# Two-layer token mixer: half of the head sums of the layer-1 attention move from TensorE to VectorE

### What is the reference?

```python
qkv = jnp.einsum('bnm,fm->bnf', x, Wqkv).reshape(b, n, 16, -1)   # q, k, v of 8 each
scores = jnp.einsum('bnhd,bngd->bnhg', q, k) / 8.0
attn = jax.nn.softmax(scores, axis=-1)
out = jnp.einsum('bnhg,bngd->bnhd', attn, v).reshape(b, n, -1)
s = jnp.einsum('bni,mi->bnm', out, Wproj) + bproj
# beside it, on the same tokens: 8 dense experts of three 128x128 layers, weighted by the top-2 gate
x = x + s * silu(ffn)
```

### What does the change do?

For tiles 1 and 3 of each block, VectorE reduces the 128x2048 weighted values over g into a 128x128 tile (`osum`), and TensorE transposes that once. Tiles 0 and 2 are summed as before. VectorE's new operations stand after `less_maxima(i, 0)` (tile 3 of the block before) and at the end of the block's program, after `less_maxima(i, 3)` (tile 1). TensorE's transpose of tile 3 stands one expert's first step later than the sum did, and that of tile 1 stands after `qkv1(i + 1, 1 - p, 0)` instead of ahead of `project(i - 1)`.

```diff
+        osum = [part(P) for _ in range(2)]
...
+        b_ov = signal("b_ov", 2)
...
+            def sum_heads(i, t):
+                dve.wait_ge(b_av.sem, b_av.at(i, t + 1))
+                v.tensor_reduce(osum[t // 2], av[1].rearrange("p (g c) -> p c g", g=H), X, ALU.add).then_inc(b_ov.sem, 1)
...  VectorE, layer1
                 maxima(i, 0)
                 less_maxima(i, 0)
+                if not first:
+                    sum_heads(i - 1, 3)
 
                 product(i, 1)
...
                 less_maxima(i, 3)
+                sum_heads(i, 1)
...  VectorE, after the last block
             inverses(NB - 1)
+            sum_heads(NB - 1, 3)
             heads_out(NB - 1)
...  TensorE
+            def transpose_sum(i, t):
+                pe.wait_ge(b_ov.sem, b_ov.at(i, t // 2 + 1))
+                nc.tensor.transpose(banks[7][:, t * P:(t + 1) * P], osum[t // 2], ident[:, :]).then_inc(b_os.sem, 1)
...
                 expert_step(i, p, 0, first)
-                if not first:
-                    sum_heads(i - 1, 3)
                 hidden_step(i, p, 1)
                 if not first:
                     inverses_T(i - 1)
+                    transpose_sum(i - 1, 3)
                 weights_T(i, p, first)
...
                 expert_step(i, p, 4)
-                sum_heads(i, 1)
                 if not first:
                     project(i - 1)
                 expert_step(i, p, 5)
                 if not last:
                     pe.wait_ge(xt_in[1 - p], loads * 16)
                     qkv1(i + 1, 1 - p, 0)
+                transpose_sum(i, 1)
                 expert_step(i, p, 6)
                 sum_heads(i, 2)
...  TensorE, after the last block
             out1(NB - 1, E - 1, last=True)
-            sum_heads(NB - 1, 3)
             inverses_T(NB - 1)
+            transpose_sum(NB - 1, 3)
             project(NB - 1)
```

### What does the profiler show before the change?

One profiled execution on the slowest core, in us unless ns is written; L12 is line 12 of the kernel. 1 busy time (PEld: TensorE's weight loads), 2 busy tenths in 40 slices (PEclk: granted clock), 3 DMA queues, 4 the chain that ended last, 5 costly groups with the idle time before them and its releaser, 6 DMA issues.

```text
span 1158.9 us, 21346 instructions
## 1 busy us (share of the span) xinstructions
PE 1032.3 (89%) x6348; PEld 804.5 (69%) x6349; DVE 812.3 (70%) x1382; ACT 662.6 (57%) x1681; POOL 647.5 (56%) x407
## 2 busy tenths in 40 slices
PE   0769999799999999738799999999999999999995
PEld 0435555699999999728566666766667666677664
DVE  6837776566666666488688767787777977778771
ACT  1336666344444444337477777677777777777673
POOL 0164554122222222242097877888877988779784
PEclk9879999899999999955699999999999999999997
DMA  9940000011111111150000000000000000000000
GB/s 253 231 144 25 27 27 19 15 40 35 36 36 33 33 32 34 33 149 1 0 10 1 19 19 18 18 0 18 18 18 18 0 18 18 18 18 0 19 10 18
DMA packets 58942, 42.92 MB, mean 37 GB/s; under 512 B 4872, under 2 KB 52370, under 8 KB 58912
## 3 DMA queue, kind: packets, MB, share of 16 engines
q1 hardware_dynamic: 54560, 34.12, 11.8%
q0 software_dynamic: 4352, 8.43, 2.3%
HBM read 20.97 MB, written 17.90 MB: 34 GB/s over the span
## 4 chain that ended last, share of the span: by engine, by line
PE 63%; POOL 12%; issue 10%; DVE 7%; ACT 4%; DMA 2%; SPq 1%; POOLq 0%; DVEq 0%; ACTq 0%
PE bank L1319 11%; PE bank L1279 11%; PE bank L1290 11%; PE bank L1213 7%; PE bank L1365 7%; POOL work L473 7%; POOL work L487 4%; PE bank L1233 4%; PE bank L1234 4%; PE bank L1343 2%; PE bank L1208 2%; ACT work L651 1%; PE bank L1380 1%; DVE work L992 1%; ACT work L625 1%
## 5 line engine op out<-in xcount | busy, mean ns | idle before, releaser
L473 POOL TENSOR_TENSOR work<-work 128x2048 f32<-128x2048 f32 x64 | 260.2, 4066 | 57.9 <-ACT work L672 57.9
L487 POOL TENSOR_TENSOR work<-work 128x512 f32<-128x512 f32 x128 | 169.8, 1326 | 39.8 <-ACT work L651 38.6
L458 POOL DMA_INDIRECT gs<-work x72 | 70.4, 978 | 200.6 <-DVE work L939 196.4
L1213 PEld LDWEIGHTS bank<-l_sb,work 128*128 128x128 f32 x1024 | 133.8, 192 | 55.0 <-issue 54.5
L1009 DVE TENSOR_TENSOR work<-bank,work 128x2048 f32<-128x2048 f32 x64 | 146.2, 2284 | 19.7 <-ACT work L678 19.7
L651 ACT ACTIVATE work<-bank,work 128x128 f32<-128x128 f32 x512 | 145.7, 365 | 24.7 <-PE bank L1213 24.7
L644 ACT ACTIVATE wm<-bank,cols_sb 128x512 f32<-128x512 f32 x128 | 88.0, 687 | 104.5 <-PE bank L1319 101.6
L1013 DVE TENSOR_REDUCE work<-work 128x256 f32<-128x2048 f32 x64 | 145.5, 2273 | 0.0
L1365 PE MATMUL bank<-ident,work 128*128 128x128 f32 x1024 | 125.7, 277 | 21.9 <-POOL work L473 20.5
L1279 PE MATMUL bank<-work 128*128 128x128 f32 x1152 | 141.4, 276 | 0.0
L1319 PE MATMUL bank<-work,l_sb 128*128 128x512 f32 x256 | 134.6, 608 | 6.3 <-ACT wm L644 6.3
(11 more groups left out here) (170 smaller groups left out, 1655.7 us busy)
## 6 DMA issues: line engine op xcount, KB each, us to landing
xs<-work SPq DMA_DIRECT2D x8, 580.5 KB, 12.9
work<-xs SPq DMA_DIRECT2D x72, 64.5 KB
x_all<-in_x SPq DMA_DIRECT2D x8, 512.0 KB, 7.3
wts<-gs SPq DMA_DIRECT2D x8, 512.0 KB, 7.2
work<-wts SPq DMA_DIRECT2D x16, 256.0 KB, 2.3
out<-work SPq DMA_DIRECT2D x16, 256.0 KB, 2.3
wts<-in_w1b SPq DMA_DIRECT2D x1, 2322.0 KB, 18.0
l_sb<-in_l SPq DMA_DIRECT2D x3, 512.0 KB
```

Source lines behind the costliest of these rows:

```text
L458: nc.gpsimd.indirect_dma_start(gs, bass.IndirectOffsetOnAxis(xsb[u][:, P:RW].bitcast(i32), 0), gout[u], None, bounds_check=ntok - 1, oob_i ...
L473: nc.gpsimd.tensor_tensor(av[t % 2].rearrange("p (g h d) -> p g h d", g=H, h=H), a_b, v_b, ALU.mult).then_inc(b_av.sem, 1)
L487: nc.gpsimd.tensor_tensor(y[p], y[p], ysc[e % 2], ALU.add).then_inc(b_ya.sem, 1)
L1213: last = mm(dst[:, j * P:(j + 1) * P], src[:, j * P:(j + 1) * P], rhs, start=True, stop=True)
```

### What were the times without the change?

| what | value |
|---|---|
| time, median of 3 (lowest to highest) | 1158.29 us (1155.43 to 1158.63) |
| profiled execution's own time | 1160.68 us |
| span of its profile | 1158.9 us |
| TensorE busy (PE) | 1032.3 us, 89% |
| VectorE busy (DVE) | 812.3 us, 70% |
| ScalarE busy (ACT) | 662.6 us, 57% |
| GpSimd busy (POOL) | 647.5 us, 56% |
| transposes of `sum_heads` (L1365, PE) | 125.7 us for 1024 |
| 900 to 1000 us, busy of 100: PE, DVE, ACT, POOL | 95.97, 79.18, 72.12, 85.18 |

### What happened to the run time?

Run time went up by 7.6%.

| run | median us (lowest to highest) | ratio to the kernel before (95% interval) |
|---|---|---|
| kernel before | 1158.46 (1155.43 to 1158.67) | 1 |
| changed kernel | 1245.49 (1244.54 to 1247.34) | 1.0760 (1.0737 to 1.0782) |

The changed kernel is slower by 87 us. The profiled execution took 1246.16 us, its span is 1244.3 us.

A forecast was written before the change was run, and what follows sets the result against it. TensorE was taken to bound layer 1, standing still about 4.7 us a block for tile 1's transpose; 1.25 us more per block, 20 us over 16 blocks, gave 1178 us, plus 16 us for the clock 1194 us, range 1170 to 1222.

The forecast's parts named there:

- That totals do not decide: Per block, busy totals would give TensorE some 3.6 us; the places of the operations in the programs decide otherwise.
- The cycle: Block from first denominator to the next: 21.5 + 13.7 + 1.5 + 0.2 = 36.9 to 37.0 us, 1.25 us more than before.
- The reduction: VectorE's two new reductions per block, each taken to cost like the 2.27 us one over 2048 elements.
- The clock: Behind TensorE's 4.7 us stop, granted clock may fall to 0.50: 1 us per block on average, 16 us in all.
- The second meeting: TensorE's transpose of tile 3 behind VectorE's other reduction: the forecast gave no wait there.
- The way to the other side: VectorE's chain shortens, less_maxima no longer beside GpSimd's products: no stop, block 32.1 us, about 1102 us; chance of faster 0.07.

### Why was the prediction right in its direction and too small in its size?

**Main cause.** The kernel became slower because TensorE's program has the one transpose of tile 1 at a place that VectorE's program reaches last: TensorE stood still there for 6.09 us in every block, more than the 3.5 us a block that the removed transposes saved. With the same work on every engine and only this transpose moved behind the last expert step (and GpSimd's wait that hung on it moved to the reduction) the kernel took 1185.8 us instead of 1245.5; with tile 1's sum left on TensorE it took 1152.2 us, 0.8% faster than before; with tile 1's sum alone moved to VectorE, 1265.4 us. The length of VectorE's reductions comes second: with that transpose moved and the reductions made short by reading neighbouring elements (the wrong ones for the result, so this only measures the time) the kernel took 1111.0 us.

**That totals do not decide: right.** The prediction said that busy time would promise a gain of 3.6 us a block and that the order takes it away. VectorE, at 84% busy after the change, was not the limit by its amount of work: with half of the added work (tile 1 alone) the time rose.

**The cycle: right in kind.** It was forecast as VectorE's run from the first denominators to the end of its block, then TensorE's run to expert 0's last layer, then the next denominators: 21.5 + 13.7 + 1.5 + 0.2, 36.9 to 37.0 us, and 1 us more on average was allowed for the clock, so 38.0 us. The trace has the same chain with 40.97 us. The 3.0 us between them are:

- *The reduction, mis-sized: 1.2 us.* The step that failed was "two reductions, each like the 2.27 us one over 2048 elements". They read 16 elements that lie 512 bytes apart, and took 3.59 to 3.78 us. Read over neighbouring elements, the order of the programs left as it was, they took 2.27 us, and the kernel 1222.9 us. VectorE's part of the cycle was so 22.7 us (904.24 to 926.93) and not 21.5. A row of an operation with the same count of elements is no row of the same operation when the access pattern differs; none before had this stride. The Trainium skill, "Advanced Engine Details and Errata", section "SBUF Cachelines", says that SBUF has lines of 16 bytes and that an access to another line each time pays a penalty; the trace agrees that the spread reads take longer, 3.6 against 2.27 us, while no run here tells the length of a line.
- *The clock, mis-sized: 0.6 us.* It was put at 1 us a block on average, as an estimate. TensorE's granted clock fell to 0.50 (1.2 GHz) in each of the eight stops looked at, and cost 1.6 us behind the stop that ended at 926.98. With 40 transposes of the identity put into the stop, the clock stayed at 1.00 and the kernel took 1225.5 us, 1.5 us a block less. The Trainium skill, "TensorE: Matmul & The Clock Gate", section "HAM oscillation — how this bites in real kernels", tells of a kernel in which a wait in every turn of the loop lets each turn start at the low clock; the trace shows the same here, 0.50 behind the stop in each of the eight blocks.
- *The second meeting, left out: 0.9 us.* Tile 3's transpose was taken to cost nothing. It came 0.9 us later than TensorE's own work would have had it: 0.2 us went in a wait just ahead of it, for the inverse denominators that ScalarE wrote only from 940.16 on, and the rest in the wait for VectorE's reduction, which could not begin before GpSimd's product ended at 938.11 and then took until 941.90. With tile 3's sum alone moved to VectorE a block was 0.7 us shorter than before, though a sum of 1.75 us had gone for a transpose of about 0.2 us: the same 0.9 us are missing. With tile 1's transpose moved away the wait for the reduction of tile 3 became the main one, 2.54 us, again with the clock at half behind it.
- The remaining 0.3 us are about what the two transposes took themselves, to which the forecast gave nothing. The denominator came 1.54 us behind expert 0's last layer (943.67 to 945.21), as forecast.

So the sum of 20 us for the cycle and 16 us for the clock was short by a factor of 2.4, and the range, up to 1222 us, did not reach 1245.5. About half of the excess of 51 us came from the reduction (26 us, by the ratios of the two kernels that differ only in its stride): it lay on the path in full as the last link before TensorE could go on, and it made the second wait too, which is gone in the kernel with the short reductions.

**The way to the other side: not seen.** VectorE's chain was to shorten, because less_maxima might no longer lie beside GpSimd's products. It did not: from the denominators to the end of less_maxima of tile 3 it took 19.2 us both before and after (904.24 to 923.42). The time of about 1102 us that was given for a kernel without the stop was close, though, to the 1111.0 us of the kernel with the transpose moved and the short reductions together, but a shorter less_maxima had no part in that: its three instances took 0.89, 2.69 and 1.11 us there, as before (0.90, 2.72 and 1.11 us). Where the forecast's figure came near, it was not by this way.

**What stays open.** The two kernels with short reductions sum the wrong elements, so 1111.0 us is not the time of a kernel that can be used. A layout in which the product is written so that the 16 terms are neighbours would let the right sum be taken at the short price, but GpSimd would then write with a stride. What that costs was not tried. Whether the stop of tile 1 could be avoided by placing VectorE's reduction earlier, instead of the transpose later, was not tried either.

### What carries over to other kernels?

Before work moves from the engine that bounds a kernel to one with time to spare, lay the two programs side by side at the place where they meet: when does the helper reach the operation, and when does the bound engine want it? Put the consumer behind the producer's real time, or the saved work comes back as a wait that is larger. And price an operation by its access pattern, not by its number of elements; a reduction that ends a chain carries any such error in full.

### What did the runs show of the hardware that was not expected?

- A reduction on VectorE of 128x2048 f32 to 128x128, 16 terms each: 2.27 us with the terms side by side, 3.59 to 3.78 us with the terms 128 elements apart. The length of the output (128 or 256 elements) made no difference: 2.27 us for both.
- TensorE's clock fell even for a short stop. In the kernel whose transpose of tile 1 stands behind the last expert step, TensorE stood still for about 2.5 us, went on at 910.35, and its clock went down behind that. Stretches of 1 us of that kernel, the first five in and behind this stop and the last behind the next one, which ended at 947.08; busy us of PE, PEld, DVE, ACT, POOL, then the granted clock, DMA share, GB/s:
```profile
908.00:909.00 1.00, 0.00 (x0) 0.00 (x0) 1.00 (x1) 0.26 (x1) 1.00 (x2) 1.00 0.01 4
909.00:910.00 1.00, 0.00 (x0) 0.00 (x0) 1.00 (x1) 0.00 (x0) 0.69 (x1) 1.00 0.95 299
...
911.00:912.00 1.00, 1.00 (x7) 1.00 (x6) 1.00 (x1) 0.79 (x2) 0.00 (x0) 0.50 0.00 0
...
914.00:915.00 1.00, 1.00 (x8) 0.90 (x8) 0.59 (x2) 0.37 (x2) 0.47 (x1) 0.81 0.00 0
915.00:916.00 1.00, 1.00 (x6) 0.64 (x5) 1.00 (x1) 0.59 (x2) 1.00 (x1) 1.00 0.00 0
...
954.00:955.00 1.00, 1.00 (x3) 0.48 (x2) 1.00 (x3) 0.69 (x1) 1.00 (x2) 0.50 0.00 0
```
  The half clock did not last equally long: it was back at 1.00 from 915 on behind the one stop, and still at 0.50 at 955 behind the other. The blocks around these two stops took 36.7 and 38.3 us. Where transposes of the identity filled the stop of tile 1, the clock stayed at 1.00 behind the 1.80 us that were left of it, and so it did behind the stop of 1.25 us that every block of the kernel before has at the sum of tile 0.
- VectorE's less_maxima, which reads and writes SBUF alone, ended 0.3 us after GpSimd's product that ran beside it, for all of the tiles 1 to 3, wherever it began: in the changed kernel it took 0.88, 2.72 and 1.10 us from 907.82, 913.91 and 922.32, and the products ended at 908.42, 916.35 and 923.13. The scores' reductions beside the same products kept their 2.27 us.
